# The place of VectorE's group output product and of the first out-projection block in a graph-attention kernel on Trainium2

## The chip, the cores and the metric

The kernel runs on the 8 cores of one Trainium2 chip. Each core takes one of the 8 batch elements, with the adjacency matrix and all weights; no core waits for another. The metric is the time of one execution on the device in microseconds (us), of the slowest core. Each core has five engines with queues of their own: TensorE (PE; its weight loads are listed apart, as PEld), VectorE (DVE), ScalarE (ACT), GpSimd (POOL) and SyncE (SP), which here only issues DMAs. An engine runs its instructions in the order in which they were written and waits on semaphores where the code says so.

## What is computed

For one batch element, with x of 1024 x 256 and adj of 1024 x 1024:

```python
def reference(x, adj, ...):
    # layer 0: masked products, normalised by rows
    q = x @ Wq0.T; k = x @ Wk0.T; v = x @ Wv0.T
    rel = adj.T * (q @ k.T)
    rel = rel / norm(rel, axis=rows)
    x = layernorm(x + rel @ v)
    # layer 1: attention with 8 heads of 32, adj as mask
    q, k, v = x @ Wq1 + bq, x @ Wk1 + bk, x @ Wv1 + bv      # split into heads
    scores = q @ k.T / sqrt(32) + (1 - adj) * -1e9
    out = softmax(scores) @ v
    return layernorm(x + out @ Wo + bo)
```

All of it is float32; the kernel splits operands into a high and a low part and runs three products where it needs the accuracy.

## The kernel before, in words

The order of the work is written out by hand: each engine has a block of code, and Python loops write its instructions in a fixed order. There is no scheduler.

The first part (to about 90 us) is layer 0 and the projections of layer 1. The change touches only the second part, the attention. It is cut into 64 units: 8 groups (g) of 8 units (r = 0 to 7). A group is 4 heads and 256 queries; a unit is one head and 128 queries. The unit u = 8g + r goes through these steps:

- TensorE, `score(u)` (L705): two matmuls give 128 x 1024 scores in PSUM banks 0 and 1 or 2 and 3.
- VectorE, `mask_scores(u)` (L1122): adds the mask, takes the row minimum (scores are negated), writes to SBUF, into one of three buffers.
- ScalarE, `exps(u)` (L924): the exponential and its row sum.
- TensorE, `turn(u)` (L717): eight 128 x 128 transposes, four into bank 4 and four into bank 5. The first four wait until bank 4 is emptied, the other four until bank 5 is (`pt_b`).
- ScalarE (L954) copies bank 4 to `pt`; VectorE (L1207) copies bank 5, except for r = 3, where ScalarE does it (L958).

The value products of a group run during the next group, `outputs` (L731): 8 small matmuls, of two of the 8 key tiles, after each odd unit, all into bank `SUMS` (the trace shows each as two, so 16). With those of r = 7 the group's output is complete. The row sums' reciprocals are made by GpSimd (L484, L487), turned by TensorE (L761) and copied by ScalarE (L931). Then:

- VectorE, `group_out(g)` (L1132): the group output product. It multiplies bank `SUMS` by the reciprocals into `QO`; it waits for the last value product (`pv_done`) and the reciprocals (`rT_ready`), and the next group's value products wait for it (`o_ready`), since they write the same bank.
- GpSimd, `split_out(g)` (L501, L503): splits `QO` into high and low part for the out-projection.
- TensorE, `project_out(n)` (L550 in this part of the program): block n of the out-projection, 12 matmuls into bank `COLS` for n = 0 and 1. Block 0 needs the output of groups 0 and 4, block 1 that of groups 1 and 5.
- VectorE, `residual_out(n)` (L1157), then statistics (L1162, L1169) and the normalisation of the output. `turn_rowsums` (L761) in the last two groups waits for the residual sum of the block, as it writes the same bank.

TensorE's loop body is turn(u), [project_out], score(u + 3), [turn_rowsums], [outputs]. VectorE's is [group_out(g - 2) at r = 0], mask_scores(u + 2), copy(u), [residual sums and statistics]. ScalarE's is copy(u), exps(u + 2).

Line 705 stands in `score`, 717 in `turn`, 731 in `outputs`, 1122 in `mask_scores`, 1132 in `group_out`, 1157 in `residual_out`.

Of the kernel before, what the change touches and what calls it, by code (L numbers as in the profile page):

```python
# [51 lines left out]
LAST = GROUPS - 1  # L52
# [67 lines left out]
def act_copies_second(u):  # L120

    g, r = divmod(u, UPG)
    return r == HPG - 1


def unit(u):

    g, r = divmod(u, UPG)
    hg, qp = divmod(g, N // GQ)
    qi, j = divmod(r, HPG)  # L130
    return g, hg, qp * GQ, qi, j


def build(nc, x, xt, adj, wq0, wk0, wv0, wq1, bq1, wk1, bk1, wv1, bv1, wo1, bo1, out):
    with ExitStack() as ctx:
# [393 lines left out]
        def _(pe):  # L529
# [163 lines left out]
            def score(u):  # L693

                g, hg, q0, qi, j = unit(u)
                if u >= 2:
                    pe.wait_ge(masked, u - 1)
                if qi == 0 and g % 2 == 0:
                    pe.wait_ge(qs_in[0][j], (g // 2 + 1) * Q_LOADS)
                if qi == 0 and g % 2 == 1 and g > 1:  # L700
                    pe.wait_ge(qs_in[1][j], (g // 2) * Q_LOADS)
                if qi == 0 and q0 == 0:
                    pe.wait_ge(ks_in[hg][j], K_LOADS[hg])
                for h in range(2):
                    last = mm(PS[:, 2 * (u % 2) + h], QS[:, g % 2, j, qi * P:(qi + 1) * P].bitcast(F32R),  # L705
                              (KS1 if hg else KS0)[:, j, h * HALF:(h + 1) * HALF].bitcast(F32R),
                              start=True, stop=True)
                last.then_inc(scores, 1)

            def turn(u):  # L710

                pe.wait_ge(probs, u + 1)
                for k, (free, turned) in enumerate(((pt_a, turned_a), (pt_b, turned_b))):
                    pe.wait_ge(free, 1 + u)
                    for i in range(TH):
                        t = k * TH + i
                        last = nc.tensor.transpose(PS[:, 4 + k, i * P:(i + 1) * P],  # L717
                                                   nr[:, u % NRING, t * P:(t + 1) * P], ident[:])
                    last.then_inc(turned, 1)

            def outputs(g, t):


                hg = unit(g * UPG)[1]
                if t == 0:
                    pe.wait_ge(pt_a, 1 + (g + 1) * UPG)
                    pe.wait_ge(pt_b, 1 + (g + 1) * UPG)
                    pe.wait_ge(o_ready, 1 + g)
                for j in range(HPG):
                    h = hg * HPG + j  # L730
                    last = mm(PS[j * HD:(j + 1) * HD, SUMS, 0:GQ], vs[:, t, h * HD:(h + 1) * HD],  # L731
                              pt[:, g % 2, j, t, :], start=(t == 0), stop=(t == T - 1))
                if t == T - 1:
                    last.then_inc(pv_done, 1)

            def last_outputs(qi, tiles):


                for t in tiles:
                    units = LAST * UPG + (qi + 1) * HPG  # L740
                    if t == 0:
                        pe.wait_ge(pt_a, 1 + units)
                        if qi:
                            pe.wait_ge(masked, UNITS)
                        else:
                            pe.wait_ge(rT_ready, 1 + LAST)
                    if t in (0, TH):
                        pe.wait_ge(pt_b, 1 + units)
                    for j in range(HPG):
                        h = (HG - 1) * HPG + j  # L750
                        last = mm(PS[j * HD:(j + 1) * HD, HALF_BANK[qi], 0:P], vs[:, t, h * HD:(h + 1) * HD],  # L751
                                  pt[:, LAST % 2, j, t, qi * P:(qi + 1) * P], start=(t == 0), stop=(t == T - 1))
                    if t == T - 1:
                        last.then_inc(pv_done, 1)

            def turn_rowsums(g):

                pe.wait_ge(rexp_ready, g + 1)
                pe.wait_ge(rT_ready, 1 + g)
                for qi in range(QT):  # L760
                    last = nc.tensor.transpose(PS[:, COLS, qi * P:(qi + 1) * P],  # L761
                                               rexp[:, qi].rearrange("p j d -> p (j d)"), ident[:])
                last.then_inc(rT_filled, 1)
# [11 lines left out]
            def project_out(n):  # L775

                whole = n < 3
                if n == 0:
                    pe.wait_ge(wo_cut, 2)

                pe.wait_ge(o_cut, GROUPS // 2 + n + 1 if whole else GROUPS // 2)
                for i, t in enumerate(range(*OUT_TILES[n])):
                    to, rows = PS[:, OUT_BANK[n], i * D:(i + 1) * D], slice(t * P, (t + 1) * P)
                    for c in range(C):
                        if whole or c < C - 1:
                            last = three_passes(to, lambda r: (o_low if r else qlo.bitcast(F32R))[:, c, rows],
                                                lambda k: wo_split[:, k, c, :], c == 0, c == C - 1)
                        else:
                            pe.wait_ge(o_ready, 1 + GROUPS // 2 + n + 1)
                            last = mm(to, QO[:, c, rows], wo[:, c, :], start=False, stop=True)  # L790
                last.then_inc(wo_filled, 1)
# [11 lines left out]
            for u in range(UNITS):  # L803
                g, r = divmod(u, UPG)
                turn(u)
                if g == LAST - 1 and r == 1 or g == LAST and r == 2:
                    project_out(g - LAST + 1)

                if u + 3 < UNITS:
                    score(u + 3)  # L810
                if g >= 1 and r == (3 if g == LAST else 4):
                    if g >= LAST - 1:

                        pe.wait_ge(wo_drained, 1 + g - LAST + 2)
                    turn_rowsums(g - 1)
                if 1 <= g < LAST and r % PV_BATCH == PV_BATCH - 1:
                    for t in range(r + 1 - PV_BATCH, r + 1):
                        outputs(g - 1, t)
                if g == LAST:
                    for t in ((0, 1), (2, 3), (4,), (5,), (6, 7), (), (), ())[r]:  # L820
                        outputs(g - 1, t)
                    last_outputs(0, ((), (), (), (), (), (0, 1), (2, 3, 4), (5, 6, 7))[r])
# [145 lines left out]
        def _(dve):  # L968
# [158 lines left out]
            def group_out(g):  # L1127

                _, hg, q0, _, _ = unit(g * UPG)
                dve.wait_ge(pv_done, 1 + g + 1)  # L1130
                dve.wait_ge(rT_ready, 1 + g + 1)
                v.tensor_tensor(QO[:, hg, q0:q0 + GQ], PS[:, SUMS, 0:GQ], rT, ALU.mult) \  # L1132
                    .then_inc(o_ready, 1)
# [25 lines left out]
            def residual_stats(n, t):  # L1159

                dve.wait_ge(wo_drained, 1 + n + 1)
                v.bn_stats(stats[:, t], x1[:, t]).then_inc(stat_step, 1)  # L1162
# [31 lines left out]
            for u in range(UNITS):  # L1194
                g, r = divmod(u, UPG)
                _, _, _, qi, j = unit(u)
                if r == 0 and g >= 2:
                    group_out(g - 2)
                if u + 2 < UNITS:
                    mask_scores(u + 2)  # L1200
                if u == 2 * UPG - 1:

                    for head in range(HPG):
                        dve.wait_ge(ks_in[1][head], K_LOADS[1])
                if not act_copies_second(u):
                    dve.wait_ge(turned_b, u + 1)
                    v.tensor_copy(pt[:, g % 2, j, TH:T, qi * P:(qi + 1) * P],  # L1207
                                  PS[:, 5].rearrange("p (t q) -> p t q", q=P)).then_inc(pt_b, 1)
                if u == 0:
                    cut(1, (3,))  # L1210
                if g == LAST and r == 5:
                    group_out(LAST - 1)

                if g >= LAST - 1:
                    n = g - LAST + 1
                    if r == 2:
                        residual_out(n)
                    if r in (4, 5):
                        residual_stats(n, OUT_TILES[n][0] + r - 4)
                    if r == 6:  # L1220
                        residual_var(n)
                if u == UNITS - 2:
                    last_reciprocals()
# [32 lines left out]
```

## Time and profile before

| | us |
|---|---|
| median of 3 runs | 234.66 (234.5 to 236.43) |
| profiled execution, its own time | 234.61 |
| span of its slowest core (core 3) | 232.8 |
| spans of the 8 cores | 231.8 to 232.8 |
| TensorE busy (matmuls; weight loads) | 221.4; 170.5 |
| VectorE busy | 176.1 |
| ScalarE busy | 158.4 |

The span goes from the first to the last instruction of a core; the time of an execution has some 1.8 us more around it. The engines work beside each other, so their busy times don't add up. The granted clock of TensorE is 0.993 to 0.998 of full speed on all cores. The attention takes the time from about 90 us to the end, with VectorE, ScalarE and TensorE all busy most of it.

### The profile page before, as it was taken

The numbers are of one execution on the slowest core, as the hardware profiler recorded it, in microseconds if no ns is written. First come the engines' busy times: TensorE is split into PE (matmuls) and PEld (weight loads), VectorE is DVE, ScalarE is ACT, GpSimd is POOL, SyncE is SP. The second block draws the span as 40 slices with busy tenths as digits, with TensorE's granted clock in tenths as the row PEclk, the third lists the DMA queues.
The fourth block names the chain that finished last, engine by engine and source line by source line (L and its number), as shares of the span: only waits on it lengthen the run. The fifth ranks groups of instructions, "written<-read, shape, count | busy, mean of one in ns | idle before, by whom it ended". The sixth has DMA issues, their size and how long they took to land.

```text
span 232.8 us, 4786 instructions; the slowest of 8 cores (231.8 to 232.8 us)
## 1 busy us (share of the span) xinstructions
PE 221.4 (95%) x1802; PEld 170.5 (73%) x1802; DVE 176.1 (76%) x322; ACT 158.4 (68%) x277; POOL 71.8 (31%) x91
## 2 busy tenths in 40 slices
PE   7999999999999998899999999999999999999991
PEld 7887889986998886576676766757667667667680
DVE  0368981689636759999889898897898888986864
ACT  3355893057921319999979889889889869976610
POOL 8100781097414800042050130320310310470352
PEclk9999999999999999999999999999999999999998
DMA  5998960000044236930010010110100100010012
GB/s 131 256 294 274 259 233 3 0 0 0 15 111 102 50 90 161 213 78 27 17 44 10 26 45 3 35 34 3 46 26 1 53 17 0 3 43 4 0 48 92
DMA packets 14214, 16.56 MB, mean 71 GB/s; under 512 B 2928, under 2 KB 10608, under 8 KB 14192
## 3 DMA queue, kind: packets, MB, share of 16 engines
q1 hardware_dynamic: 14192, 16.26, 25.4%
q8 instruction: 14, 0.23, 0.4%
q14 instruction: 8, 0.07, 0.1%
HBM read 8.39 MB, written 1.05 MB: 41 GB/s over the span
## 4 chain that ended last, share of the span: by engine, by line
PE 75%; DVE 10%; DMA 5%; ACT 4%; issue 2%; SPq 2%; POOL 0%; POOLq 0%; DVEq 0%
PE PS L717 23%; PE PS L550 22%; PE PS L731 12%; PE PS L705 10%; DMA pt<-in_L_gnn_Wv 5%; DVE nr L1122 4%; PE PS L655 3%; PE PS L751 2%; DVE pt L1207 2%; ACT nr L924 2%; PE PS L575 1%; SPq L364 1%; DVE PS L1030 1%; PE PS L616 1%; PE PS L761 1%
## 5 line engine op out<-in xcount | busy, mean ns | idle before, releaser
L1122 DVE CUSTOM_DVE_ANT_0 nr<-PS,negmask 128x1024 f32<-128x1024 f32 x64 | 77.8, 1217 | 3.4 <-issue 2.5
L924 ACT ACTIVATE nr<-nr,least 128x1024 f32<-128x1024 f32 x64 | 73.5, 1148 | 4.2 <-DVE least L1122 3.3
L717 PEld LDWEIGHTS PS<-ident,nr 128*128 128x128 f32 x512 | 54.7, 141 | 27.2 <-issue 19.5
L717 PE MATMUL PS<-ident,nr 128*128 128x128 f32 x512 | 71.0, 279 | 3.3 <-ACT pt L954 1.3
L954 ACT ACTIVATE pt<-PS 128x512 f32<-128x512 f32 x64 | 37.9, 592 | 13.4 <-PE PS L717 12.8
L1207 DVE COPY pt<-PS 128x512 f32<-128x512 f32 x56 | 38.5, 688 | 10.6 <-PE PS L717 10.5
L705 PE MATMUL PS<-KS,QS 128*128 128x512 f32 x128 | 45.1, 434 | 0.0
L484 POOL TENSOR_TENSOR rrow<-rowsum,minus 128x8 f32<-128x8 f32 (+1 forms) x8 | 12.5, 1563 | 87.8 <-ACT nr L924 87.8
L731 PE MATMUL PS<-pt,vs 128*32 128x256 f32 x448 | 30.2, 385 | 0.0
L550 PE MATMUL PS<-v0h,rel 128*128 128x256 f32 x128 | 23.8, 284 | 0.0
L550 PE MATMUL PS<-G,xT 128*128 128x512 f32 x96 | 22.5, 392 | 0.4 <-DVE G L980 0.4
L731 PEld LDWEIGHTS PS<-pt,vs 128*32 128x32 f32 x448 | 11.6, 109 | 15.0 <-issue 10.0
L881 ACT ACTIVATE rel<-PS 128x512 fp32r<-128x512 f32 x16 | 9.6, 600 | 18.0 <-DVE PS L1030 17.5
L550 PEld LDWEIGHTS PS<-G,xT 128*128 128x128 f32 x96 | 17.8, 188 | 4.2 <-DVE G L980 0.6
L550 PEld LDWEIGHTS PS<-v0h,rel 128*128 128x128 f32 x128 | 20.2, 191 | 0.1
L705 PEld LDWEIGHTS PS<-KS,QS 128*128 128x128 f32 x128 | 19.5, 191 | 0.3
L550 PE MATMUL PS<-v0l,rel 128*128 128x256 f32 x64 | 18.1, 283 | 0.0
L446 POOL TENSOR_TENSOR QO<-QO,sq 128x512 f32<-128x512 f32 x12 | 15.5, 1295 | 4.2 <-ACT sq L885 3.0
L980 DVE TENSOR_TENSOR rel<-PS,rel 128x512 fp32r<-128x512 f32 x16 | 11.0, 686 | 2.4 <-ACT sq L885 2.4
L903 ACT ACTIVATE k<-PS,bkc 128x512 fp32r<-128x512 f32 x4 | 2.8, 695 | 14.2 <-PE PS L655 14.2
L550 PEld LDWEIGHTS PS<-v0l,rel 128*128 128x128 f32 x64 | 12.3, 192 | 0.1
L924 ACT ACTIVATION_READ_ACCUMULATOR nr<-nr,least 128x1 f32 x64 | 12.3, 192 | 0.0
(103 smaller groups left out, 264.0 us busy)
## 6 DMA issues: line engine op xcount, KB each, us to landing
negmask<-in_adj SPq DMA_DIRECT2D x4, 1024.0 KB, 15.0
KS<-k SPq DMA_DIRECT2D x16, 128.0 KB
KS<-k SPq DMA_DIRECT2D x24, 64.0 KB, 2.0
QS<-QO SPq DMA_DIRECT2D x48, 32.0 KB, 1.9
xTin<-in_xT SPq DMA_DIRECT2D x4, 256.0 KB, 6.6
xs<-in_x SPq DMA_DIRECT2D x1, 1024.0 KB, 12.5
QS<-qlo SPq DMA_DIRECT2D x24, 32.0 KB, 1.9
out<-x SPq DMA_DIRECT2D x3, 256.0 KB, 2.4
```

Of the source, the lines that this page charges most:

```text
L446: pool.tensor_tensor(sums, sq[:, (i - 1) % SQ] if m == 1 else sums, sq[:, i % SQ], ALU.add) \
L484: pool.tensor_tensor(rrow[:, cols], rowsum[:, units], minus[:, cols], ALU.pow).then_inc(rrow_ready, 1)
L550: last = mm(to, stationary(r), moving(k), start=first and n == 0, stop=final and n == 2)
L705: last = mm(PS[:, 2 * (u % 2) + h], QS[:, g % 2, j, qi * P:(qi + 1) * P].bitcast(F32R), (KS1 if hg else KS0)[:, j, h * HALF:(h + 1) * HALF ...
L717: last = nc.tensor.transpose(PS[:, 4 + k, i * P:(i + 1) * P], nr[:, u % NRING, t * P:(t + 1) * P], ident[:])
L731: last = mm(PS[j * HD:(j + 1) * HD, SUMS, 0:GQ], vs[:, t, h * HD:(h + 1) * HD], pt[:, g % 2, j, t, :], start=(t == 0), stop=(t == T - 1))
L881: act.activation(rel[:, 0, m, :], PS[:, bank(("rel", h, m))], ACT.Copy).then_inc(high, 1)
L924: act.activation(nr[:, u % NRING], nr[:, u % NRING], ACT.Exp, bias=least[:, u:u + 1], scale=-1.0, accum_out=rowsum[:, u:u + 1]).then_inc(p ...
L954: act.activation(pt[:, g % 2, j, 0:TH, qi * P:(qi + 1) * P], PS[:, 4].rearrange("p (t q) -> p t q", q=P), ACT.Copy).then_inc(pt_a, 1)
L980: v.tensor_tensor(dst, PS[:, bank(name)], hi.bitcast(F32), ALU.subtract) \
L1122: v.tensor_tensor_reduce(out=nr[:, u % NRING], in0=PS[:, k:k + 2].rearrange("p k n -> p (k n)"), in1=negmask[:, q0 // P + qi], scale=1.0, ...
L1207: v.tensor_copy(pt[:, g % 2, j, TH:T, qi * P:(qi + 1) * P], PS[:, 5].rearrange("p (t q) -> p t q", q=P)).then_inc(pt_b, 1)
```

## The change

In groups 2 to 6, `group_out(g - 2)` at r = 0 no longer stands ahead of mask_scores(u + 2), but behind the copy of the second half of unit u. In group 7 it stays where it was. And in group 6, `project_out(0)` stands behind turn of r = 2 instead of r = 1, and its `residual_out(0)` at r = 3 instead of r = 2. Block 1, in group 7, keeps its places (r = 2 for both).

```diff
             for u in range(UNITS):
                 g, r = divmod(u, UPG)
                 turn(u)
-                if g == LAST - 1 and r == 1 or g == LAST and r == 2:
+                if g >= LAST - 1 and r == 2:
                     project_out(g - LAST + 1)
...
-                if r == 0 and g >= 2:
+                if r == 0 and g == LAST:
                     group_out(g - 2)
                 if u + 2 < UNITS:
                     mask_scores(u + 2)
...
                     v.tensor_copy(pt[:, g % 2, j, TH:T, qi * P:(qi + 1) * P],
                                   PS[:, 5].rearrange("p (t q) -> p t q", q=P)).then_inc(pt_b, 1)
+                if r == 0 and 2 <= g < LAST:
+                    group_out(g - 2)
...
-                    if r == 2:
+                    if r == 3 - n:
                         residual_out(n)
```

On VectorE at the head of group 2 (units 15 and 16), before. `least` is the row minimum that belongs to the mask instruction above it:

```order
124 L1207 COPY pt<-PS 128x4x128
125 L1132 TENSOR_TENSOR QO<-PS,k 128x256
126 L1122 ISA nr,least<-PS,negmask 128x1024
127 L1122 ISA least 128x1
128 L1207 COPY pt<-PS 128x4x128
129 L1122 ISA nr,least<-PS,negmask 128x1024
```

The same place, changed:

```order
124 L1207 COPY pt<-PS 128x4x128
125 L1122 ISA nr,least<-PS,negmask 128x1024
126 L1122 ISA least 128x1
127 L1207 COPY pt<-PS 128x4x128
128 L1132 TENSOR_TENSOR QO<-PS,k 128x256
129 L1122 ISA nr,least<-PS,negmask 128x1024
```

The product (L1132) has moved past one mask and one copy, and now stands between copy(16) and mask(19). The heads of groups 3 to 6 change in the same way.

On TensorE in group 6, from the value products of r = 7 of the group before, before:

```order
298 L731 MATMUL PS<-pt,vs 32x256 x8
299 L717 MATMUL PS<-ident,nr 128x128 x8
300 L705 MATMUL PS<-KS,QS 128x512 x2
301 L717 MATMUL PS<-ident,nr 128x128 x8
302 L550 MATMUL PS<-wv0T,qlo 128x256 x2
...
309 L550 MATMUL PS<-wv0T,w 128x256
310 L705 MATMUL PS<-KS,QS 128x512 x2
311 L731 MATMUL PS<-pt,vs 32x256 x8
312 L717 MATMUL PS<-ident,nr 128x128 x8
```

The same place, changed:

```order
298 L731 MATMUL PS<-pt,vs 32x256 x8
299 L717 MATMUL PS<-ident,nr 128x128 x8
300 L705 MATMUL PS<-KS,QS 128x512 x2
301 L717 MATMUL PS<-ident,nr 128x128 x8
302 L705 MATMUL PS<-KS,QS 128x512 x2
303 L731 MATMUL PS<-pt,vs 32x256 x8
304 L717 MATMUL PS<-ident,nr 128x128 x8
305 L550 MATMUL PS<-wv0T,qlo 128x256 x2
...
312 L550 MATMUL PS<-wv0T,w 128x256
313 L705 MATMUL PS<-KS,QS 128x512 x2
```

The block of the out-projection (L550) has moved past the scores of one unit, the value products and the transposes of turn(50).

## Rows read from the trace of the kernel before

**Rows 1.** The page, part 1: busy us, share of the span, instructions

```profile
PE 221.4 (95%) x1802; PEld 170.5 (73%) x1802; DVE 176.1 (76%) x322; ACT 158.4 (68%) x277; POOL 71.8 (31%) x91
```

**Rows 2.** The chain that ended last: start us, us, what

```profile
119.37 1.04 PE PS L731 x16
120.44 0.06 DVE QO L1132
...
188.65 1.41 PE PS L550 x12
```

**Rows 3.** Stretches between starts of L731: us, busy of each engine (instructions)

```profile
119.30:123.71 4.41, 4.17 (x37) 2.65 (x37) 3.91 (x10) 3.65 (x7) 1.13 (x2) 1.00 0.17 45
123.71:127.64 3.93, 3.93 (x37) 2.65 (x36) 3.57 (x8) 3.53 (x8) 0.00 (x0) 1.00 0.00 0
184.63:190.44 5.81, 5.57 (x49) 4.05 (x48) 4.55 (x10) 4.94 (x9) 1.13 (x2) 1.00 0.11 28
```

**Rows 4.** Waits, 105 to 216 us: us in total, times, longest

```profile
PEld PS L717 <- DVE pt L1207: 2.6, 6, 0.5
PE PS L717 <- DVE pt L1207: 1.2, 5, 0.2
```

**Rows 5.** Timeline about the head of group 2: start us, us, engine [idle before]

```profile
116.36 0.86 PEld L717 LDWEIGHTS PS<-ident,nr 128*128 128x128 f32 x8 [0.41 <-issue]
117.49 0.69 DVE L1207 COPY pt<-PS 128x512 f32<-128x512 f32 x1 [0.47 <-PE PS L717]
117.77 0.89 PEld L717 LDWEIGHTS PS<-ident,nr 128*128 128x128 f32 x8 [0.28 <-issue]
119.25 0.69 DVE L1207 COPY pt<-PS 128x512 f32<-128x512 f32 x1
120.30 0.85 PEld L717 LDWEIGHTS PS<-ident,nr 128*128 128x128 f32 x8 [0.41 <-issue]
120.44 0.42 DVE L1132 TENSOR_TENSOR QO<-PS,k 128x256 f32<-128x256 f32 x1 [0.50 <-PE PS L731]
120.78 1.21 DVE L1122 CUSTOM_DVE_ANT_0 nr<-PS,negmask 128x1024 f32<-128x1024 f32 x1
121.76 0.42 PEld L717 LDWEIGHTS PS<-ident,nr 128*128 128x128 f32 x4 [0.34 <-issue]
121.92 0.69 DVE L1207 COPY pt<-PS 128x512 f32<-128x512 f32 x1
122.03 1.15 ACT L924 ACTIVATE nr<-nr,least 128x1024 f32<-128x1024 f32 x1 [0.39 <-DVE least L1122]
122.52 1.21 DVE L1122 CUSTOM_DVE_ANT_0 nr<-PS,negmask 128x1024 f32<-128x1024 f32 x1
122.66 0.42 PEld L717 LDWEIGHTS PS<-ident,nr 128*128 128x128 f32 x4 [0.48 <-DVE pt L1207]
125.84 0.69 DVE L1207 COPY pt<-PS 128x512 f32<-128x512 f32 x1 [0.36 <-PE PS L717]
```

**Rows 6.** Timeline at the head of group 5: copy(39) and turn(40)

```profile
168.60 0.69 DVE L1207 COPY pt<-PS 128x512 f32<-128x512 f32 x1
169.29 0.85 PEld L717 LDWEIGHTS PS<-ident,nr 128*128 128x128 f32 x8 [0.41 <-issue]
```

**Rows 7.** Timeline in group 6: product, split, out-projection, mask(52), turn(50), copy(52)

```profile
185.77 0.42 DVE L1132 TENSOR_TENSOR QO<-PS,k 128x256 f32<-128x256 f32 x1 [0.50 <-PE PS L731]
186.84 0.73 POOL L503 TENSOR_TENSOR w<-QO,qlo 128x256 fp32r<-128x256 f32 x1 [0.18 <-POOL qlo L501]
188.40 0.48 PE L550 MATMUL PS<-wv0T,qlo 128*128 128x256 f32 x2
190.69 1.22 DVE L1122 CUSTOM_DVE_ANT_0 nr<-PS,negmask 128x1024 f32<-128x1024 f32 x1 [1.01 <-issue]
191.44 0.86 PEld L717 LDWEIGHTS PS<-ident,nr 128*128 128x128 f32 x8 [0.41 <-issue]
196.51 0.69 DVE L1207 COPY pt<-PS 128x512 f32<-128x512 f32 x1 [0.36 <-PE PS L717]
```

## The prediction

> **What bounds the kernel now.** I read the shares of the page first. TensorE's matmuls are busy 95% of the span and its weight loads 73% [rows 1], so the span is TensorE's, and only time in which TensorE stands still or works uselessly can be won. The chain of waits confirms it: from 100 us to 228 us it runs on TensorE's lines nearly throughout. The exceptions are what matters here. At the head of each of the groups 2 to 6 the chain leaves TensorE after the last product with the values (L731), goes over VectorE's group output product (L1132), the masking of a score tile (L1122) and the copy of a turned half (L1207), and comes back to TensorE in the middle of a unit's transposes ([rows 2] has the start of the first detour). It does that five times, from about 119.4 us to 184.7 us, every 16.3 us in the same pattern; group 7 has no such place in the chain.
>
> I took the size of each detour from the stretches between two starts of L731. A pair of units (one score, eight transposes, again a score, eight transposes, eight value products that the trace shows as sixteen) takes 3.93 us where nothing interferes, and 4.41 us at the head of group 2. At the head of group 6 it takes 5.81 us with the out-projection in it, whose twelve matmuls take 1.41 us in the chain [rows 2, 3]: 4.40 without them. So a head costs 0.48 us more than an ordinary pair. The list of waits agrees: TensorE's weight loads stood idle before L717 for VectorE's copy 2.6 us in six places, at most 0.5 each [rows 4].
>
> **Why the head stalls.** Units are numbered by u, the head of group g is u = 8g; take g = 2. VectorE ends copy(15) and its next instruction is the product, which needs the last value product of TensorE. It starts at 120.44, after 0.50 us of idling; mask(18) starts 0.34 later, copy(16) at 121.92. TensorE's turn(17) has issued its first four transposes from 121.76, could go on 0.42 later at 122.18, but must wait for copy(16) to empty the bank and goes on at 122.66, 0.74 after the copy's start. That is the 0.48 [rows 5].
>
> **The product behind the copy.** The same instructions run, none is added. Nothing waits for what TensorE has not long done, except the copies:
> - mask(18) follows copy(15) directly. Its scores were issued ahead of the last value products, so before 119.30. Two neighbours, copy and mask, start 0.60 apart (121.92 and 122.52), so it starts at 119.25 + 0.60 = 119.85 instead of 120.78, and copy(16) could start 1.14 later, at 120.99.
> - copy(16) now waits for the transposes instead. In an ordinary pair a copy starts 1.13 us after the unit's transposes do (116.36 to 117.49), so it starts at 120.30 + 1.13 = 121.43, and TensorE's second half is free to go at 121.43 + 0.74 = 122.17 against the 122.18 at which it gets there [rows 5]. The stall goes, with next to nothing to spare. An ordinary pair has the same narrow fit.
> - One thing stays: at the head TensorE idles 0.34 before turn(17), in the ordinary pair 0.28 before turn(15) (117.77) [rows 5]. I read it as ScalarE's extra wait ahead of its copy there, which the change leaves. So the gain per head is 0.48 at most and 0.42 at least if that 0.06 becomes a cost of the head by itself; I take 0.45, in the middle. Five heads: 5 x 0.45 = **2.25 us**, from 2.1 to 2.4.
> - The tightest head is that of group 5, where copy(39) began late, at 168.60. There mask(42) and copy(40) could follow at 168.60 + 0.60 + 1.14 = 170.34, and the transposes allow the copy at 169.29 + 1.13 = 170.42 [rows 6]. It still holds, by 0.08.
>
> **What is late next.** The product now stands between copy(16) and mask(19): start at 121.43 + 0.60 = 122.03, mask(19) 0.34 later at 122.37, where it started at 122.52 before. Though TensorE is 0.45 earlier, VectorE is thus only 0.15 earlier. copy(18) idled 0.36 for TensorE before [rows 5]; it keeps 0.36 - 0.45 + 0.15 = 0.06 of that, or 0.14 when counted from the start of mask(20) (122.37 + 1.14 + 0.60 + 1.14 = 125.25 against 125.84 - 0.45 = 125.39). So the moved product is hidden, and from that copy on VectorE is paced by TensorE again. ScalarE waited 0.39 for mask(18) ahead of exp(18) at 122.03 [rows 5]; that wait goes. Who waits for the product: the first value product of the next unit pair, which overwrites its bank, begins at 123.71 - 0.45 = 123.26, and the product ends at 122.45; GpSimd's split of the output, of which only the last is urgent (below). The product issues no DMA; SyncE's queue and its semaphores are untouched.
>
> **The out-projection one unit later.** It needs GpSimd's split of group 4, which ended 1.80 us after the product's start (185.77 to 186.84 + 0.73). The product moves from 185.77 to 184.63 + 1.00 + 1.13 + 0.60 = 187.36, so the split is ready at 189.2. In its old place the block began at 188.40; without the stall TensorE would be there at 187.9 and wait 1.3 us. In its new place TensorE comes to it after turn(50), which by the trace begins at 191.44 - 1.41 - 0.45 = 189.58 and whose eight weight loads take 0.86: 190.4, with 1.2 us to spare [rows 2, 3, 5, 7]. The same twelve matmuls run, so its own cost is 0. Behind it now stands score(53) instead of score(52): where the block began at 188.40 the next mask started at 190.69, so mask(53) can start only at 190.4 + 2.29 = 192.7, residual_out(0) 1.14 later, mask(54) 0.6 after that (194.4), and copy(52) could start at 195.6. It is due at 196.51 - 0.45 = 196.06 [rows 7]. TensorE's turn of the row sums, which waits for the residual sum, comes after that. Hidden, cost 0, cover 0.4 us.
>
> **Sum.** The profiled execution took 234.61 us, 232.8 of span and 1.8 around it; 234.61 - 2.25 = 232.36. The median of the runs shown, 234.66, is 0.05 above it: I forecast **232.4**, and from 232.2 to 232.6 by the ends above. The rest of the kernel, up to 119 us and from group 7 on, keeps its order and is chained by TensorE; it moves as a block.
>
> **A rule against a row.** By the rows of matmuls alone TensorE idles for the copies 1.2 us in five places [rows 4], which would make 233.5 of the forecast. I go by the weight loads' 0.48 and the pair's 0.48, because a matmul's end in the trace contains its draining. The Trainium skill, "Perfetto Trace Analysis", section "Identifying the Most-Contended Engine", says that busy time of matmuls is a poor measure since they are pipelined, and to use the weight loads; this trace agrees, 0.24 against 0.48 for the same stall.
>
> **Rivals.**
> 1. The likeliest, above: 232.4. Chance 0.78.
> 2. The fit of 0.01 us at copy(16), 0.08 in group 5 and 0.06 to 0.14 at copy(18) gives way, for instance because the product takes its full 0.60 in the queue (two semaphores stand ahead of it) instead of 0.34. Then some 0.1 to 0.3 us per head comes back, 5 x 0.2 = 1.0: 233.4. For it: VectorE is near its limit here. Against it: ordinary pairs live with the same fit. Chance 0.11.
> 3. No gain: the transposes of the head are held by something else that ends at 122.66 by accident, such as ScalarE's chain over exp. Against it: exp and its first-half copy were through before. 234.6. Chance 0.05.
> 4. Slower. GpSimd's split, whose longer part takes 0.73 us [rows 7], now runs beside mask(19) and copy(17) instead of mask(18) and copy(16). If that part blocked VectorE, each head would pay 0.73 - 0.13 of slack = 0.6, 5 x 0.6 = 3.0 against 2.25 won: 235.4; it turns slower once VectorE loses over 0.13 + 0.45 = 0.58 per head. Against it: mask(18) took 1.21 us with the split beside it, mask(19) 1.21 without [rows 5]. Chance 0.03. The Trainium skill, "SBUF — State Buffer", section "SBUF: two separate sides", has an exclusive port that VectorE and GpSimd take in turns, on VectorE's side only in certain fast modes or with two inputs in SBUF; the mask and the copy read scores or transposes from PSUM, so by that rule too there is no block.
> 5. More than 2.4: ScalarE's and VectorE's earlier finish also removes small waits in group 6. About 231.9. Chance 0.03.
>
> **Numbers.** A measurement of this kernel can tell about 1% from no change, 2.35 us here, so 232.3. The likeliest case lies just above that line; with 0.2 us of scatter between executions it falls below it in some 0.37 of its 0.78. With rival 5 that makes 0.40 for faster, 0.56 for the same, and 0.04 for slower, rival 4 and what I don't see. The range takes in the ends of the sum with that scatter, and rival 2: 231.9 to 233.6.
>
> **What would show it.** In the profile of the changed kernel: pairs at the heads of 3.93 to 4.00 us; no weight load idle for copies at the heads; the chain without L1132; copy(16) idle shortly for TensorE; the out-projection without a wait at 190 to 191 us; mask(53) waiting for its scores. The prediction is wrong if a pair behind the head grows (rival 2), if turn(17) still breaks in two with another releaser (rival 3), or if masks beside GpSimd's split take over 1.5 us (rival 4).

## The result, and the profile after

| | before | changed |
|---|---|---|
| median of all runs, us | 235.12 (10 runs) | 232.27 (9 runs) |
| profiled execution, its own time, us | 234.61 | 232.02 |
| span of its slowest core, us | 232.8 (core 3) | 230.2 (core 0) |
| spans of the 8 cores, us | 231.8 to 232.8 | 229.0 to 230.2 |

The ratio of the changed kernel's time to the time before is 0.9871, with a 95% interval from 0.9837 to 0.9904. Some executions of both kernels ran with a lower granted clock on some cores; they are left out of the ratio though not of the medians. When the changed kernel was measured again beside the experiments, the ratio was 0.9904 (0.9889 to 0.9919), 232.31 against 234.51 us. The first ratio taken alone is 3.0 us, with an interval from 2.3 to 3.8; the second is 2.25, from 1.9 to 2.6. The traces below add up to 2.38, which lies in both. So the change makes the kernel faster by about 1%, some 2.3 us.

The heads are where the time went. The stretches between starts of L731, of the changed kernel: the head of group 2, the pair behind it, the head of group 6, and the two pairs behind that, of which the first has the out-projection block in it.

```profile
118.94:122.90 3.96, 3.96 (x38) 2.67 (x37) 3.61 (x8) 3.58 (x7) 0.56 (x2) 1.00 0.19 50
122.90:126.83 3.93, 3.93 (x38) 2.65 (x37) 3.88 (x8) 3.49 (x8) 0.57 (x1) 1.00 0.03 8
182.43:186.39 3.96, 3.96 (x37) 2.67 (x37) 3.60 (x8) 3.58 (x7) 0.56 (x2) 1.00 0.16 41
186.39:191.63 5.24, 5.24 (x49) 4.15 (x48) 3.87 (x7) 3.77 (x8) 0.57 (x1) 1.00 0.00 0
191.63:195.68 4.05, 4.05 (x40) 2.97 (x39) 3.79 (x8) 3.63 (x7) 0.00 (x0) 1.00 0.00 0
```

Compare [rows 3]: the head of group 2 took 4.41 us with matmuls busy 4.17 of it, and takes 3.96, all of it busy. The pair behind is 3.93 as before. The head of group 6 with the block took 5.81; now the head takes 3.96 and the block lies in the next pair.

The same head as a timeline, the rows that answer to [rows 5]:

```profile
118.89 0.69 DVE L1207 COPY pt<-PS 128x512 f32<-128x512 f32 x1
119.50 1.22 DVE L1122 CUSTOM_DVE_ANT_0 nr<-PS,negmask 128x1024 f32<-128x1024 f32 x1
119.94 0.85 PEld L717 LDWEIGHTS PS<-ident,nr 128*128 128x128 f32 x8 [0.41 <-issue]
121.07 0.69 DVE L1207 COPY pt<-PS 128x512 f32<-128x512 f32 x1 [0.35 <-PE PS L717]
121.41 0.86 PEld L717 LDWEIGHTS PS<-ident,nr 128*128 128x128 f32 x8 [0.34 <-issue]
121.68 0.41 DVE L1132 TENSOR_TENSOR QO<-PS,k 128x256 f32<-128x256 f32 x1
122.01 1.21 DVE L1122 CUSTOM_DVE_ANT_0 nr<-PS,negmask 128x1024 f32<-128x1024 f32 x1
122.74 0.73 POOL L503 TENSOR_TENSOR w<-QO,qlo 128x256 fp32r<-128x256 f32 x1 [0.18 <-POOL qlo L501]
124.89 0.08 DVE L1122 DVE_READ_ACCUMULATOR2_ANT least<- 128x1 f32 x1
125.03 0.69 DVE L1207 COPY pt<-PS 128x512 f32<-128x512 f32 x1
```

turn(17) at 121.41 is one run of eight weight loads; before it broke in two, four at 121.76 and four at 122.66. VectorE's copy(16) now idles 0.35 us for TensorE and starts 1.13 after the transposes (119.94 to 121.07), and the product follows it without a wait. The mask beside GpSimd's split takes 1.21. In front of copy(18) 0.14 us lie between the start of the minimum's row (124.89) and the copy's (125.03).

The list of waits of the changed kernel, 103 to 214 us, that of TensorE's weight loads:

```profile
PEld PS L717 <- issue: 17.3, 46, 0.5
...
PEld PS L717 <- DVE pt L1207: 0.2, 1, 0.2
```

The 2.6 us in six places of [rows 4] are 0.2 in one, and no matmul waits for a copy any more. In the chain of waits the changed kernel goes through the head on TensorE alone:

```profile
119.01 1.00 PE PS L731 x16
120.01 1.02 PE PS L717 x8
121.03 0.47 PE PS L705 x2
121.50 1.00 PE PS L717 x8
122.50 0.47 PE PS L705 x2
```

In group 6 the rows that answer to [rows 7] are the product, the end of the split, the block, the weight loads of turn(51), mask(53), the residual sum, and copy(52):

```profile
185.17 0.41 DVE L1132 TENSOR_TENSOR QO<-PS,k 128x256 f32<-128x256 f32 x1
...
186.23 0.73 POOL L503 TENSOR_TENSOR w<-QO,qlo 128x256 fp32r<-128x256 f32 x1 [0.18 <-POOL qlo L501]
...
188.24 0.48 PE L550 MATMUL PS<-wv0T,qlo 128*128 128x256 f32 x2
...
189.97 1.03 PEld L717 LDWEIGHTS PS<-ident,nr 128*128 128x128 f32 x8
...
190.53 1.22 DVE L1122 CUSTOM_DVE_ANT_0 nr<-PS,negmask 128x1024 f32<-128x1024 f32 x1 [1.32 <-PE PS L705]
...
191.69 0.69 DVE L1157 TENSOR_TENSOR x<-PS,x 128x512 f32<-128x512 f32 x1
...
193.76 0.69 DVE L1207 COPY pt<-PS 128x512 f32<-128x512 f32 x1 [0.26 <-PE PS L717]
```

The split ends at 186.96, the block begins at 188.24 without a wait. The weight loads of turn(51), at 189.97, follow those of the scores with no idle time; in ordinary pairs they idle 0.28.

The sum over the part that changed: from the start of the value products ahead of the head of group 2 to the end of VectorE's last instruction it was 119.30 to 230.64, 111.34 us, and is 118.94 to 227.90, 108.96: 2.38 less. Of this 5 x 0.45 = 2.25 are the heads and 0.10 is the block in its new place (5.24 instead of 3.93 + 1.41). Another 0.36 us (119.30 against 118.94) was there before group 2, where nothing was changed. In all the profiles that point lies between 118.8 and 120.0 us, so it is scatter of the first part. For that reason two profiles should not be compared by their whole spans.

### The profile page after: what moved, and what is told of

Read it like the earlier page. It is cut to its first block, busy times and chain, and to the rows that moved or that the text cites. A ratio compares the mean times of both kernels' runs of the same rounds, so it can differ in the third digit from the quotient of the medians.

```text
span 230.2 us, 4786 instructions; the slowest of 8 cores (229.0 to 230.2 us)
## 1 busy us (share of the span) xinstructions
PE 220.8 (96%) x1802; PEld 171.5 (74%) x1802; DVE 175.7 (76%) x322; ACT 157.9 (69%) x277; POOL 71.8 (31%) x91
## 4 chain that ended last, share of the span: by engine, by line
PE 90%; DVE 4%; ACT 3%; issue 1%; POOL 1%; POOLq 0%; DVEq 0%
PE PS L717 26%; PE PS L550 22%; PE PS L731 12%; PE PS L705 12%; PE PS L655 4%; PE PS L556 3%; PE PS L575 3%; PE PS L589 2%; PE PS L751 2%; ACT nr L924 2%; PE PS L563 1%; PE PS L616 1%; PE PS L761 1%; ACT pt L954 1%; DVE rel L980 1%
## 5 line engine op out<-in xcount | busy, mean ns | idle before, releaser
L717 PE MATMUL PS<-ident,nr 128*128 128x128 f32 x512 | 69.9, 279 | 2.0 <-ACT pt L954 1.1
L731 PE MATMUL PS<-pt,vs 128*32 128x256 f32 x448 | 30.2, 385 | 0.0
L550 PE MATMUL PS<-v0h,rel 128*128 128x256 f32 x128 | 23.8, 284 | 0.0
L731 PEld LDWEIGHTS PS<-pt,vs 128*32 128x32 f32 x448 | 11.6, 109 | 15.0 <-issue 8.6
L550 PE MATMUL PS<-G,xT 128*128 128x512 f32 x96 | 22.4, 391 | 0.0
L550 PEld LDWEIGHTS PS<-G,xT 128*128 128x128 f32 x96 | 17.8, 188 | 3.6
L550 PEld LDWEIGHTS PS<-v0h,rel 128*128 128x128 f32 x128 | 20.2, 191 | 0.1
L550 PE MATMUL PS<-v0l,rel 128*128 128x256 f32 x64 | 18.1, 283 | 0.0
L550 PEld LDWEIGHTS PS<-v0l,rel 128*128 128x128 f32 x64 | 12.2, 191 | 0.1
```

What stands on the lines that cost most here:

```text
L550: last = mm(to, stationary(r), moving(k), start=first and n == 0, stop=final and n == 2)
```

## The experiments

All edits but one are made to the changed kernel and are shown against it; e2 is shown against the kernel before. Ratios are to the kernel before, with 95% intervals. Two sets of four ran, each set on one chip. I go by the traces' pairs first, because they tell 0.05 us where the times tell about 0.5. The same sum as above, from the value products ahead of the head of group 2 to the end of VectorE's last instruction, shows how well the traces repeat: the two of the changed kernel agree to 0.01 us.

| run | this part of the trace, us | against the changed kernel |
|---|---|---|
| before | 111.34 | +2.38 |
| changed | 108.96 | 0 |
| e1, the product alone | 110.40 | +1.44 |
| e2, the block alone | 111.25 | +2.29 |
| e3, the product between | 109.19 | +0.23 |
| e4, the product twice | 109.70 | +0.74 |
| e5, without ScalarE's wait | 108.82 | -0.14 |
| e6, the changed kernel again | 108.96 | 0.00 |
| e7, group 7 too | 109.76 | +0.80 |
| e8, two small steps | 108.79 | -0.17 |

**e1, the product alone.** The out-projection block and its residual sum are back in their old places.

```diff
-                if g >= LAST - 1 and r == 2:
+                if g == LAST - 1 and r == 1 or g == LAST and r == 2:
                     project_out(g - LAST + 1)
...
-                    if r == 3 - n:
+                    if r == 2:
                         residual_out(n)
```

> Only the product moves; the out-projection block 0 and its residual sum stay at r = 1 and r = 2 of group 6. My theory: the five heads win their 0.45 us each (2.25 in all), but TensorE comes to the block at about 185.8 us (the start of the scores behind turn(49) in the changed kernel's trace, 185.75) while GpSimd's split of group 4 ends at 186.96, so it waits 1.2 to 1.3 us there, and 0.1 of the block's new place is lost: 1.3 to 1.4 us above the changed kernel, 1.1 to 1.3 below the kernel before. Rival: the block's move was not needed, because the wait is shared with other slack: within 0.3 us of the changed kernel.

Ratio 0.9949 (0.9930 to 0.9969). The heads of groups 2 to 5 take 3.96 us. The head of group 6, and the weight loads of turn(49) and of the block in it:

```profile
183.08:189.80 6.72, 5.61 (x50) 4.11 (x49) 4.55 (x10) 4.84 (x9) 1.13 (x2) 1.00 0.10 27
```

```profile
185.55 0.86 PEld L717 LDWEIGHTS PS<-ident,nr 128*128 128x128 f32 x8 [0.34 <-issue]
187.73 0.30 PEld L550 LDWEIGHTS PS<-wv0T,qlo 128*128 128x128 f32 x2 [1.32 <-issue]
```

It takes 6.72 us where 3.96 + 1.41 = 5.37 would do; the block's weight loads idled 1.32. The waits name GpSimd's L503, the split, as what the first matmul of the block waited for:

```profile
PE PS L550 <- POOL w L503: 1.1, 1, 1.1
```

So of the 2.25 us won at the heads 1.35 go to this wait, and with the lost 0.10 of the block's new place the kernel lands 1.4 us above the changed one. The traces say 110.40 against 108.96 us from the group 2 head on; by the ratios of e1 and e6 it is 1.1 us (0.9949 - 0.9904 of 234.5), with intervals that hold 1.4. By either measure the rival, that the block need not move, is out: it had to move because the product had moved.

**e2, the block alone.** The kernel before, with only the block and its residual sum moved.

```diff
-                if g == LAST - 1 and r == 1 or g == LAST and r == 2:
+                if g >= LAST - 1 and r == 2:
                     project_out(g - LAST + 1)
...
-                    if r == 2:
+                    if r == 3 - n:
                         residual_out(n)
```

> Only the out-projection block 0 and its residual sum move; the product stays ahead of the mask in all groups. My theory: the heads keep their 0.48 us pauses; the block in its new place saves 0.10 us (the two pairs of group 6 behind the head took 5.24 in the changed kernel, where 3.93 + 1.41 = 5.34 would be the sum): 0.1 us below the kernel before, no difference that can be measured. Rival: a good part of the gain is the block's: 0.5 us or more below the kernel before.

Ratio 1.0011 (0.9992 to 1.0029): no difference. The head of group 2 and the pair with the block:

```profile
119.93:124.34 4.41, 4.17 (x37) 2.65 (x36) 3.91 (x10) 3.65 (x7) 1.13 (x2) 1.00 0.19 50
189.67:194.92 5.25, 5.25 (x50) 4.16 (x49) 3.57 (x7) 3.82 (x8) 0.00 (x0) 1.00 0.00 0
```

The heads keep 4.41, all five; the pair with the block takes 5.25, so 0.09 less than its parts. The gain of the whole change is thus the product's, and what the block's move does is to keep it (e1).

**e3, the product between mask and copy.**

```diff
                 if u + 2 < UNITS:
                     mask_scores(u + 2)
+                if r == 0 and 2 <= g < LAST:
+                    group_out(g - 2)
...
                                   PS[:, 5].rearrange("p (t q) -> p t q", q=P)).then_inc(pt_b, 1)
-                if r == 0 and 2 <= g < LAST:
-                    group_out(g - 2)
```

> The product stands between mask(8g + 2) and copy(8g) in groups 2 to 6, all else as in the changed kernel. In the changed kernel VectorE idled 0.35 us ahead of copy(8g), and a product takes 0.34 from its start to the next start. Theory: it fits there, copy(8g) starts where it did (121.07 in group 2), save in a head whose copy(8g - 1) came late; and mask(8g + 3) starts 0.3 us earlier. TensorE paces either way: within 0.3 us of the changed kernel. Rival (the fit is so narrow that any work ahead of the copy is paid by TensorE): a pause of 0.2 to 0.35 us in each head returns, 1.0 to 1.7 us above the changed kernel.

Ratio 0.9904 (0.9881 to 0.9927), the same as the changed kernel's second measurement. The heads of groups 2 and 5:

```profile
118.88:122.83 3.95, 3.95 (x37) 2.67 (x36) 3.94 (x10) 3.57 (x7) 1.13 (x2) 1.00 0.18 46
166.50:170.68 4.18, 4.17 (x37) 2.65 (x36) 4.18 (x10) 3.71 (x7) 1.14 (x2) 1.00 0.15 39
```

Four heads take 3.95 or 3.96, that of group 5 takes 4.18, 0.22 more. There copy(39) started at 166.81, 0.31 behind the value products' start, and not beside it as in group 2 (118.83 and 118.88), so the product had no room in front of copy(40): the second four transposes of turn(41) waited.

```profile
169.63 0.42 PEld L717 LDWEIGHTS PS<-ident,nr 128*128 128x128 f32 x4 [0.24 <-DVE pt L1209]
```

(L1209 is the copy's line in this kernel.) What counts is therefore that the product doesn't wait for TensorE's last value product while a mask and a copy queue behind it. Whether it stands ahead of or behind the copy costs nothing where VectorE has time, and 0.2 us where it comes late.

**e4, the product twice.** Twice the work at the new place; the additional product goes to a spare place.

```diff
                 dve.wait_ge(rT_ready, 1 + g + 1)
+                if 2 <= g + 2 < LAST:
+                    v.tensor_tensor(k0[:, g // 3, (1 + g % 3) * GQ:(2 + g % 3) * GQ], PS[:, SUMS, 0:GQ], rT, ALU.mult)
                 v.tensor_tensor(QO[:, hg, q0:q0 + GQ], PS[:, SUMS, 0:GQ], rT, ALU.mult) \
```

> In the heads of groups 2 to 6 the product is made twice behind copy(8g), once into a spare place and once into QO: the dose of work at the new place doubles, copy(8g) stays where it is. Each mask(8g + 3) and all behind it on VectorE come 0.34 us later. Theory: the cover behind the copy is 0.14 us (VectorE idled 0.14 ahead of copy(18) in the changed kernel), so 0.2 us per head come back as pauses of TensorE at turn(8g + 3), 5 x 0.2 = 1.0 us above the changed kernel. Rival (VectorE's work at the heads is covered well): no pause, within 0.2 us of the changed kernel.

Ratio 0.9928 (0.9904 to 0.9951), about 0.6 us above the changed kernel, with intervals that overlap. The pair behind the head of group 2, and the one behind the head of group 6:

```profile
122.78:126.91 4.13, 4.12 (x38) 2.66 (x37) 4.13 (x8) 3.43 (x8) 0.74 (x1) 1.00 0.00 0
187.03:192.27 5.24, 5.24 (x50) 4.15 (x49) 4.11 (x7) 3.77 (x8) 0.74 (x1) 1.00 0.00 0
```

Four pairs grew from 3.93 to 4.12 or 4.13, the 0.2 us of the expectation. The fifth, in group 6, didn't, since the block of the out-projection gives VectorE time there: 4 x 0.2 = 0.8 us, not 1.0. The expectation had only VectorE in mind. The timeline shows a second path. The second mask behind the head came 0.33 later, ScalarE's exp(19) waited for it, and its next copy, which turn(19) needs, was late too:

```profile
123.49 1.16 ACT L924 ACTIVATE nr<-nr,least 128x1024 f32<-128x1024 f32 x1 [0.69 <-DVE least L1122]
...
124.64 0.58 ACT L954 ACTIVATE pt<-PS 128x512 f32<-128x512 f32 x1
...
125.11 0.69 DVE L1209 COPY pt<-PS 128x512 f32<-128x512 f32 x1
...
125.33 0.94 PEld L717 LDWEIGHTS PS<-ident,nr 128*128 128x128 f32 x8 [0.42 <-issue]
```

The idle time ahead of turn(19) is 0.42 instead of 0.28: ScalarE's copy ends at 125.22 and the turn begins 0.11 behind it, the same distance as everywhere (see the last section). The remaining 0.05 of the pair lies in the weight loads themselves (0.94 instead of 0.89), which I read as their second half waiting for VectorE's copy. The cover behind the moved product is thus real and thin.

**e5, ScalarE without its wait at the heads.**

```diff
                     for head in range(HPG):
                         act.wait_ge(ks_in[1][head], K_LOADS[1])
-                if r == 0 and g >= 2:
-
-                    act.wait_ge(pv_done, 1 + g - 1)
                 act.wait_ge(turned_a, u + 1)
```

> The changed kernel without ScalarE's wait for the value products (pv_done) ahead of its copy at the head of groups 2 to 7. TensorE's transposes of that unit stand behind those products in its queue, so the copy's wait for the transposes already covers it, as VectorE's does. Theory: the wait's own handling delays the copy by 0.06 us and is why TensorE idled 0.34 ahead of turn(8g + 1) instead of 0.28; now it idles 0.28 and the pairs at the heads take 3.93 instead of 3.96: 0.03 x 5, at most 0.2 us in all, not measurable in the time but to be seen in the trace. Rival: the 0.06 belongs to something else of a head, and 0.34 and 3.96 stay.

Ratio 0.9908 (0.9891 to 0.9925), as good as the changed kernel's. The head of group 2, and turn(16), ScalarE's copy and turn(17) there (L951 is its line in this kernel):

```profile
119.62:123.55 3.93, 3.93 (x37) 2.65 (x37) 3.58 (x8) 3.59 (x7) 0.53 (x2) 1.00 0.19 50
```

```profile
120.62 0.86 PEld L717 LDWEIGHTS PS<-ident,nr 128*128 128x128 f32 x8 [0.41 <-issue]
...
121.31 0.60 ACT L951 ACTIVATE pt<-PS 128x512 f32<-128x512 f32 x1 [0.32 <-PE PS L717]
...
122.02 0.89 PEld L717 LDWEIGHTS PS<-ident,nr 128*128 128x128 f32 x8 [0.28 <-issue]
```

0.34 became 0.28 and 3.96 became 3.93 at all five heads. ScalarE's copy started 0.75 us behind the transposes with the wait (119.94 to 120.69 in the changed kernel) and 0.69 without it (120.62 to 121.31). So the wait, though already met by then, cost the copy 0.06 us. TensorE began its next transposes 0.06 earlier, and half of that was left at the end of the pair.

**e6, the changed kernel again.** No edit.

> The changed kernel once more, to stand beside the others on one chip. By the traces it should be 2.4 us below the kernel before (five heads 2.25, the block's place 0.1), a ratio of 0.990. Rival: the first measurement's 0.987, 3.0 us, which would mean a gain that the two traces don't show.

Ratio 0.9904 (0.9889 to 0.9919), 2.25 us; pairs of 3.96 at all heads and 5.24 with the block. It agrees with what the traces add up to. The interval of the first ratio, 0.9837 to 0.9904, just reaches it.

**e7, group 7 too.**

```diff
-                if r == 0 and g == LAST:
-                    group_out(g - 2)
...
-                if r == 0 and 2 <= g < LAST:
+                if r == 0 and g >= 2:
                     group_out(g - 2)
```

> The product stands behind the copy in group 7 as well. There value products follow turn(56) at once (at 202.20 us in the changed kernel) and need the bank that the product empties. Theory: the product can start only at 200.70 + 1.13 + 0.60 = 202.43 and frees the bank at about 202.95, so TensorE pauses 0.7 to 0.8 us, once: 0.75 us above the changed kernel. Rival: TensorE has slack in group 7, no difference.

Ratio 0.9941 (0.9927 to 0.9954), 0.9 us above the changed kernel beside it (0.9941 - 0.9904 of 234.5). The first unit of group 7 with its value products, and the first of them:

```profile
200.51:203.79 3.28, 2.57 (x27) 1.55 (x27) 3.05 (x8) 2.97 (x5) 0.75 (x2) 1.00 0.00 0
```

```profile
203.82 1.07 PE L731 MATMUL PS<-pt,vs 128*32 128x256 f32 x16 [0.74 <-DVE QO L1132]
```

3.28 us against 2.50 in the changed kernel, a pause of 0.8 where 0.75 was expected. This is the other end of the product's room: it must be through before the next value products, which in group 7 come one unit earlier.

**e8, two small steps more.** e5's edit, and the second statistics of block 0 a unit later.

```diff
-                    if r in (4, 5):
-                        residual_stats(n, OUT_TILES[n][0] + r - 4)
+                    if r in (4, 6 - n):
+                        residual_stats(n, OUT_TILES[n][0] + (r > 4))
```

> The changed kernel without ScalarE's wait of the heads, and with the second row statistics of block 0 at r = 6 of group 6 instead of r = 5. In the changed kernel the last pair of group 6 took 4.02 us instead of 3.93, because copy(54) started late (197.91) behind the statistics and TensorE's weight loads in turn(55) took 0.98 instead of 0.89. Theory: that pair takes 3.93, and with the 0.03 per head the kernel is 0.25 us faster than the changed one, by the trace. Rival: the statistics are late wherever they stand, and the pair keeps 4.02 or the next one grows.

Ratio 0.9903 (0.9888 to 0.9917), no better than e6 by the times. The last pair of group 6 and the unit behind it, first of e8, then of the changed kernel:

```profile
196.58:200.51 3.93, 3.93 (x37) 2.65 (x36) 3.64 (x10) 3.48 (x7) 2.17 (x3) 1.00 0.00 0
200.51:203.06 2.55, 2.55 (x27) 1.52 (x26) 2.55 (x5) 1.92 (x4) 1.24 (x4) 1.00 0.00 0
```

```profile
195.68:199.70 4.02, 4.02 (x37) 2.65 (x36) 4.02 (x10) 3.52 (x7) 2.19 (x3) 1.00 0.02 4
199.70:202.20 2.50, 2.50 (x28) 1.55 (x27) 2.13 (x5) 2.04 (x4) 1.39 (x3) 1.00 0.00 0
```

The pair lost its 0.09, and the unit behind it, in which VectorE is now busy throughout, gave 0.05 back. The rival was half right. With the heads' 0.03 the kernel has 0.17 us less in its trace than the changed one, which no time here can tell from nothing.

## Why the prediction was right

**The size of a head.** Forecast as a gain of 0.42 to 0.48 per head, 0.45 taken. It is 0.45 in all five (4.41 to 3.96). The two ends were told apart by e5: what stays, 0.03, is half of ScalarE's 0.06.

**What fits behind what.** mask(18) was forecast 0.60 behind copy(15): 0.61. copy(16) 1.13 behind the transposes: 1.13. The product 0.60 behind it and mask(19) another 0.34: 0.61 and 0.33. The slack ahead of copy(18), 0.06 to 0.14: 0.14. The head of group 5, which had 0.08 to spare by the forecast, went through at 3.96, with 0.09 us between the mask's last row (168.60) and the copy (168.69); e3, which takes 0.33 of VectorE's time ahead of the copy there, broke just this head.

**The block.** Spare time of 1.2 us for the split: it ended at 186.96, the block began at 188.24, 1.28. A wait of 1.3 us in the old place: 1.32 in e1. mask(53) 2.29 behind the block's start: 188.24 to 190.53.

**Two terms were mis-sized.** The block's move was put at exactly nothing and saves 0.10 us, in the changed kernel and alone in e2. And the cover ahead of copy(52) was put at 0.4 us; the copy idled 0.26. The second follows in part from the first, as the copy came due 0.10 earlier. Only the first enters the sum: 2.38 us in the traces against the 2.25 forecast. The forecast of 232.4 stands against a median of 232.27, and 2.25 us of gain against 2.25 in e6. That these two agree to the last digit is luck: e6's interval runs from 1.9 to 2.6 us, and the traces say 2.38. The faster side was given 0.40 and the side within 1% 0.56, with the value just above that line; the first ratio lies beyond the line and the second just within it, and the intervals of both hold the line, so the runs don't decide between the two sides.

**The rivals.** That the fit gives way (rival 2) did not happen. It was near, though: the product put ahead of the copy cost 0.22 us at one head (e3), and a second product behind it 0.19 at four (e4). No second releaser held turn(17) (rival 3). GpSimd's split beside mask(19) left it at 1.21 us (rival 4). By the Trainium skill, "SBUF — State Buffer", section "SBUF: two separate sides", a VectorE instruction shuts GpSimd out, or is shut out, only in a 2-port mode or with two inputs in SBUF, so no block was due for this mask, which reads its scores from PSUM; the trace agrees.

**The weight loads against the matmuls.** The idle rows of matmuls had 1.2 us to win, those of weight loads 2.4 (five times 0.48); 2.25 were won at the heads. The Trainium skill, "Perfetto Trace Analysis", section "Identifying the Most-Contended Engine", warns against the matmuls' busy time as a measure of TensorE, since matmuls are pipelined, and names the weight loads' busy share beside the share of peak arithmetic. That is said of busy time; read for idle time in the same way, it agrees with this result.

## What to carry to other kernels

Say the bounding engine waits for certain results of a helper engine. Then an instruction on the helper that is not urgent, but itself waits for the bounding engine's latest result, should not stand ahead of the urgent ones: here one product of 0.42 us in the wrong place cost TensorE 0.45 us at each of five heads. It was the waiting more than the work: with one mask put ahead of it the same product stood before the copy at no cost in four of five heads (e3). Its room has two ends, found in the trace as the idle time of its own engine behind the urgent work, and as the next use of the buffer that it empties (e7). When such an instruction moves, follow what it feeds: without moving the out-projection block as well, 1.44 of the 2.38 us in the traces were lost (e1).

## What the runs showed that was not expected

Matmuls put ahead of the transposes of an odd unit, where no value products stand, come cheaper than their length. The block of 1.41 us of matmuls added 1.31 to 1.32 to its pair, in the changed kernel and in e2, and ahead of turn(51) the weight loads did not idle where they idle 0.28 in ordinary pairs. The turn of the row sums (L761) shows the same: 0.22 us in the chain, 0.12 in its pair (4.05 against 3.93).

The traces tell why. Here are ScalarE's copy of bank 4 and TensorE's next turn in the changed kernel, in an ordinary pair, and the same copy at the head of group 2, whose turn(17) is shown above at 121.41:

```profile
116.70 0.60 ACT L954 ACTIVATE pt<-PS 128x512 f32<-128x512 f32 x1 [0.50 <-PE PS L717]
...
117.41 0.89 PEld L717 LDWEIGHTS PS<-ident,nr 128*128 128x128 f32 x8 [0.28 <-issue]
...
120.69 0.60 ACT L954 ACTIVATE pt<-PS 128x512 f32<-128x512 f32 x1 [0.38 <-PE PS L717]
```

The copies end at 117.30 and 121.29, and the turns begin 0.11 and 0.12 us behind them. From 103 to 215 us this holds in all ten traces: wherever the weight loads idle between the scores and the transposes of an odd unit, be it 0.28, 0.34 (the heads), 0.42 (e4) or more, they begin 0.11 or 0.12 behind the end of that copy. Where the row sums' turn or the block stands between, the distance is mostly 0.21 or more, up to 1.29, and the weight loads do not idle. So in an ordinary pair TensorE waits shortly for ScalarE to empty bank 4, although the page's 95% for its matmuls and the chain of waits show it as bounding alone (the profile gives "issue" as the releaser). Some 0.1 us of the pair's 3.93 is this wait, by what the block saved. An experiment that removes it in every pair was not made, so what the whole kernel would gain by it stays open.
